# Attention masks on VectorE: the pos mask of two steps in one instruction

## What was changed

The pos masks of both steps of a pair are made by one instruction, at the front of the pair, and `neg_masks` of the pair follows at once. It reads the signs of both steps, so the sign buffer has four steps: the two new ones lie in the memory of `w_hl`, which the first stage is done with. VectorE makes its sign tile two steps ahead, the gather moves from the fourth to the fifth step of a head, and GpSimd's wait follows it. The first four steps are made as before.

```diff
+            more_sign = w_hl[:].rearrange("p l k c -> p (l k c)")[:, 0:SIGNS * G * R // 2].bitcast(i8).rearrange("p (s t n) -> p s t n", s=SIGNS, t=G)
+
+            def sign_of(s):
+                return (sign if s < RING + SIGNS or s // UPS % 2 == 0 else more_sign)[:, s % SIGNS]
...
-            GATHER_AT = 3
+            GATHER_AT = 4
...
+            def sign_free(s):
+
+                return s - SIGNS + 1 if s < RING + SIGNS else max(s // UPS - 1, RING // UPS) * UPS
...
-                        pool.wait_ge(pos_ready, (h + 1) * GROUPS + GATHER_AT + 1)
+                        pool.wait_ge(masks_ready, (h + 1) * GROUPS + GATHER_AT + 2)
...
                     if s >= SIGNS:
-                        act.wait_ge(pos_ready, s - SIGNS + 1)
+                        act.wait_ge(pos_ready, sign_free(s))
+                    if s == RING + SIGNS:
+                        act.wait_ge(h_done, MT)
...
-                        dve.wait_ge(pos_ready, s - SIGNS + 1)
+                        dve.wait_ge(pos_ready, sign_free(s))
+                    if s == RING + SIGNS:
+                        dve.wait_ge(h_done, MT)
...
+                def pos_masks(s):
+
+                    two, g = slice(s % RING, s % RING + UPS), s % GROUPS
+                    signs_of = sign if s // UPS % 2 == 0 else more_sign
+                    if s < GROUPS:
+                        dve.wait_ge(near_ready, (s + UPS) * G)
+                    dve.wait_ge(masks_used, s + UPS - RING)
+                    dve.wait_ge(sign_dve, s + UPS)
+                    dve.wait_ge(sign_act, s + UPS)
+                    nc.vector.scalar_tensor_tensor(out=pos[:, two].rearrange("p r t n -> p (r t n)").bitcast(u32),
+                                                   in0=signs_of[:].rearrange("p r t n -> p (r t n)").bitcast(u32), scalar=POS * EACH_BYTE,
+                                                   in1=near[:, g * G:(g + UPS) * G, :].rearrange("p t n -> p (t n)").bitcast(u32),
+                                                   op0=ALU.bitwise_xor, op1=ALU.bitwise_and).then_inc(pos_ready, UPS)
...
                 signs(RING)
+                signs(RING + 1)
                 low_pos(1)
...
-                    pos_mask(s)
+                    if s % UPS == 0:
+                        pos_masks(s)
+                        neg_masks(s + UPS - 1)
                     if h >= 1 and g == GATHER_AT:
                         gather(h - 1)
...
-                    if s + 1 < STEPS:
-                        signs(s + 1)
+                    if s + UPS < STEPS:
+                        signs(s + UPS)
                     if made and s % UPS == 0:
                         weigh_pos(u)
-                    if s % UPS == UPS - 1:
-                        neg_masks(s)
                     if s > RING and s % UPS == 0 and u - 1 < UNITS:
                         low_pos(u - 1)
```

More of the change, by code:

```diff
@@ L426, in sign_tile @@
                     h, g = divmod(s, GROUPS)
-                    last = nc.scalar.activation(sign[:, s % SIGNS, t, :], s1_b[:, h % 2, :], ACT.Sign,
+                    last = nc.scalar.activation(sign_of(s)[:, t, :], s1_b[:, h % 2, :], ACT.Sign,
                                                 bias=s2p[:, 0, g * G + t, h:h + 1])
@@ L556, in signs @@
                     for t in range(dve_tiles(s)):
-                        last = nc.vector.tensor_scalar(sign[:, s % SIGNS, t, :].bitcast(u8), s1_b[:, h % 2, :],
+                        last = nc.vector.tensor_scalar(sign_of(s)[:, t, :].bitcast(u8), s1_b[:, h % 2, :],
                                                        s2p[:, 1, g * G + t, h:h + 1], float(BOTH), ALU.is_lt, ALU.mult)
@@ L574, in pos_mask @@
                     dve.wait_ge(sign_act, s + 1)
-                    nc.vector.scalar_tensor_tensor(out=words(pos, s % RING), in0=words(sign, s % SIGNS), scalar=POS * EACH_BYTE,
+                    nc.vector.scalar_tensor_tensor(out=words(pos, s % RING), in0=sign_of(s).rearrange("p t n -> p (t n)").bitcast(u32), scalar=POS * EACH_BYTE,
                                                    in1=near_words(s), op0=ALU.bitwise_xor,
                                                    op1=ALU.bitwise_and).then_inc(pos_ready, 1)
+                def pos_masks(s):
[10 more added lines that the diff above has]
+                                                   op0=ALU.bitwise_xor, op1=ALU.bitwise_and).then_inc(pos_ready, UPS)
                 def neg_mask(s):
```

## What the kernel has to compute

```python
h = jnp.einsum('ni,hif->hnf', x, W)
s1 = jnp.einsum('hnf,hf->hn', h, a1)
s2 = jnp.einsum('hnf,hf->hn', h, a2)
scores = jax.nn.leaky_relu(s1[:, :, None] + s2[:, None, :], negative_slope=ALPHA)
scores = jnp.where(adj[None] > 0, scores, NEG_BIG)
att = jax.nn.softmax(scores, axis=-1)
out = jnp.einsum('hnm,hmf->hnf', att, h)
...
x = _layernorm(x + jax.nn.elu(out), axis=-1)
```

## The kernel as it stood

| what | us |
|---|---|
| time, median of 3 runs | 453.73 (453.3 to 454.44) |
| the profiled execution: its time, its span | 453.12, 449.9 |
| busy in the span: VectorE, TensorE, ScalarE | 415.8, 405.7, 346.8 |
| the first pos mask of the loop (step 4) starts at | 162.87 |
| the last gather starts its last instructions at | 426.5 |
| a join (L602), mean | 0.694 |
| an instruction of the gather (L628, four per head with L634), median | 0.556 |
| starts of 12 matmuls of one tile and side, each after the other | 302.78, 303.47, 304.15 |
| TensorE waiting for neg (L589) from 200 to 435 | 3.8 |
| ScalarE waiting for pos (L576) from 200 to 435 | 3.5 |

### Profiler output for the unedited kernel

The page is one execution under the profiler, slowest core; times in us unless marked ns, Lnnn a source line. Parts: engine busy times, 40 slices in busy tenths (PEclk is TensorE's granted clock), DMA queues, the critical chain, the costliest instruction groups (busy, mean ns, idle before and its releaser), DMA issues. The chain is left out here.

```text
span 449.9 us, 13421 instructions; the slowest of 8 cores (446.2 to 449.9 us)
## 1 busy us (share of the span) xinstructions
PE 405.7 (90%) x5569; PEld 330.2 (73%) x5569; DVE 415.8 (92%) x716; ACT 346.8 (77%) x513; POOL 26.6 (6%) x33
## 2 busy tenths in 40 slices
PE   3879999999999979999999999999999999999800
PEld 0334444444444579999999999999999999999800
DVE  3789999899997999999999999999999999999890
ACT  4134554668876569999999999999999999999320
POOL 0000000000000000020020020020020020030010
PEclk9989999999999999999999999999999999999965
DMA  7777899988995452311281211211211212000003
GB/s 178 221 234 234 277 297 311 301 275 293 303 311 166 156 118 40 60 27 25 62 166 27 60 27 26 62 25 27 62 26 25 62 25 51 3 1 4 1 5 143
DMA packets 47972, 53.07 MB, mean 118 GB/s; under 512 B 33008, under 2 KB 33056, under 8 KB 47904
## 3 DMA queue, kind: packets, MB, share of 16 engines
q1 hardware_dynamic: 47904, 52.13, 40.4%
HBM read 44.14 MB, written 7.99 MB: 116 GB/s over the span
## 5 line engine op out<-in xcount | busy, mean ns | idle before, releaser
L427 ACT ACTIVATE sign<-s_b,s2p 128x768 int8<-128x768 f32 x294 | 250.5, 929 | 5.3 <-DVE pos L576 5.2
L907 PE MATMUL psum<-ring,pos 128*128 128x130 f16 x2304 | 163.6, 220 | 7.2 <-DVE neg L589 3.8
L907 PE MATMUL psum<-vn,neg 128*128 128x130 f16 x2304 | 162.5, 220 | 0.0
L907 PEld LDWEIGHTS psum<-ring,pos 128*128 128x128 fp8e4 x2304 | 139.7, 97 | 9.5 <-issue 8.7
L861 PE MATMUL psum<-w_hl,ring 128*128 128x512 f16 x576 | 136.0, 388 | 11.2 <-DVE ring L506 9.7
L907 PEld LDWEIGHTS psum<-vn,neg 128*128 128x128 fp8e4 x2304 | 138.8, 98 | 0.0
L861 PEld LDWEIGHTS psum<-w_hl,ring 128*128 128x128 f16 x576 | 53.8, 99 | 73.5 <-ACT ring L389 9.6
L576 DVE SCALAR_TENSOR_TENSOR pos<-sign,near 128x768 uint32<-128x768 uint32 x96 | 91.4, 952 | 0.7 <-ACT sign L427 0.7
L409 ACT ACTIVATE vn<-big 128x520 f16<-128x520 f32 x48 | 31.1, 648 | 40.6 <-DVE big L539 40.5
L557 DVE TENSOR_SCALAR sign<-s_b,s2p 128x768 uint8<-128x768 f32 x90 | 55.7, 619 | 0.0
L589 DVE TENSOR_SCALAR neg<-pos 128x1536 uint32<-128x1536 uint32 x46 | 43.8, 953 | 0.1
(11 more groups left out here) (69 smaller groups left out, 163.9 us busy)
## 6 DMA issues: line engine op xcount, KB each, us to landing
vn<-in_x_c SPq DMA_DIRECT2D x24, 512.0 KB, 6.8
work<-in_adj_t SPq DMA_DIRECT2D x20, 384.0 KB, 6.3
adj_more<-in_adj_t SPq DMA_DIRECT2D x18, 384.0 KB, 6.9
weighed_rows<-big SPq DMA_DIRECT2D x24, 260.0 KB, 6.0
big<-weighed_rows SPq DMA_DIRECT2D x24, 260.0 KB, 3.9
s_b<-in_adj_t SPq DMA_DIRECT2D x10, 384.0 KB, 6.9
s_b<-s_rows SPq DMA_DIRECT2D x8, 384.0 KB, 4.1
vn<-in_x_own SPq DMA_DIRECT2D x6, 256.0 KB, 5.4
```

Of the source, the lines that this page charges most:

```text
L427: last = nc.scalar.activation(sign[:, s % SIGNS, t, :], s1_b[:, h % 2, :], ACT.Sign, bias=s2p[:, 0, g * G + t, h:h + 1])
L907: last = nc.tensor.matmul(acc_of(h, j, side), mask[:, s % RING, t, j * P:(j + 1) * P].bitcast(f8), values, start=first and j == rows[0], s ...
```

## Expected

VectorE set the pace before; then VectorE and ScalarE taking turns would bound it: 7.66 us a pair against 5.73, 85 us over 44 pairs, plus about 2 at the end. Forecast 541 us, 8 in 10 between 529 and 556.

## Measured

Run time went up by 21.4%.

| | us |
|---|---|
| time after, median of 4 runs | 551.53 (551.25 to 551.64) |
| time before, beside it, median of 4 runs | 454.09 (453.3 to 455.78) |
| ratio, 95% interval | 1.2139 (1.2103 to 1.2175) |
| span of the profiled execution after | 548.5 |

A forecast was written before the change was run, and what follows sets the result against it.

The forecast's parts named there:

- What decides is an order that the diff leaves alone.: ScalarE makes the high part before signs the front pos now needs, so VectorE and ScalarE take turns; 1.93 us lost per pair.
- Join and gather: Additions to a pair's 7.04 us: join 0.61 in half the pairs, gather 1.9 in one of six; 7.66 on average.
- The other way that it named: ScalarE not held by the high part, double pos at neg's rate: TensorE and ScalarE bound at about 5.5 us a pair, 446 us.
- The size of a turn: One pair's path through VectorE and ScalarE, from pos to the three signs: 7.04 us in all before join and gather.
- The duration of the double pos: VectorE's pos mask for two steps, estimated at 1.75 us from the slope between the 520-element and 768-element rows.
- The handovers: Passing results between VectorE and ScalarE within a pair's path, put at 0.06 us in all.
- 5.73 us a pair before: Mean pair of the kernel before, 46 pairs from 162.87 to 426.5 us, the base for the loss per pair.
- the last two pairs and the work behind them: The ending two pairs, which make no unit, were to lose about 2 us more.
- Taking an instruction away is worth little.: One mask instruction fewer per pair on VectorE gains little: neighbours already overlap, 0.95 us pos starting its successor 0.87 later.
- VectorE sets the pace.: In the mask stage before, VectorE is busy 49.97 of 50 us, ScalarE 49.43 and TensorE 49.33; VectorE bounds.
- A lower clock of TensorE as a further cost: On the high side, TensorE's clock could fall in its new gaps and cost more; no size given.

## Afterwards

### Why the prediction was right, and which term was too small

**Main cause, shown.** The time rose by 97.4 us because VectorE and ScalarE began to take turns. The double pos at the front of a pair reads the signs of both steps. ScalarE makes those of the second step behind the high part of a unit, and that high part waits for VectorE's weighing, which stands behind the masks of the pair before. In a pair that makes a unit VectorE then idled about 2 us for the signs and ScalarE 1.65 to 3.53 us for the weighing (VectorE 1.46 to 2.14; pairs from 280 to 330 us). With the two jobs swapped on ScalarE alone the changed kernel took 468.17 us instead of 551.53: 82 of the 97 us. With one pos mask per step again and all else of the change kept, ScalarE's order too, it took 464.87 us, and VectorE did not wait for signs. With the high part put two steps earlier in ScalarE's order in the kernel before, and no part of the change, that kernel took 576.18 us. So neither the other sign buffer nor the moved gather makes the loss, but an order in which each engine waits for the other in every pair.

**"What decides is an order that the diff leaves alone."** The forecast was that ScalarE makes the high part ahead of signs that pos now needs at once, and that the two engines so take turns. Right, and the forecast of the path was right instruction by instruction: pos, neg, sign, weighing, high part, three signs, pos. Join and gather added to it as forecast, because they stand between pos and the weighing: 7.86 us in a pair with a join (282.21 to 290.07) and 9.13 in one with the gather (305.16 to 314.29), against 7.24 without either. The other way that it named, a ScalarE that the high part does not hold and a double pos at the rate of neg (0.95 us), did not come: the high part waited in nearly every pair, and the double pos took 1.76 us.

**The size of a turn: the term that was too small.** It was put at 7.04 us without join and gather and measured 7.24. The duration of the double pos was right, 1.76 us against an estimated 1.75. The handovers were not: neg starts 0.11 us after the end of pos where 0.03 was assumed, and pos starts 0.13 us after ScalarE's last sign has ended, again for 0.03. The mean turn was 7.87 us (164.60 to 511.00, 44 turns) against 7.66. 44 times 0.21 us is 9.2 us of the 10.5 us by which the time, 551.5, lies above the forecast 541; the loop also began 1.7 us later.

Two further terms were off and nearly offset each other. The forecast set the turn against 5.73 us a pair before, an average over 46 pairs that also held the work behind the last pair; from pos to pos the same 44 pairs had taken 5.60 us (162.87 to 409.22), so a turn cost 2.27 us more than before, not 1.93. On the other side the last two pairs and the work behind them, up to the last gather, took 2.6 us less than before (16.83 and 14.25), where about 2 more were forecast.

**"Taking an instruction away is worth little."** It was worth less than that: with the turn gone, by the swap on ScalarE, the kernel was still 15.4 us slower than before. The forecast saw that neg must now wait for pos. It did not see that pos, too, stood right behind a sign that it reads. In the swapped kernel the wait of neg cost 0.20 us a pair, and that of pos 0.28 us in 38 of 46 pairs (in the others something else stands between the sign and pos), against a saving of 0.07 from the merge (two steps of 0.87 before, one of 1.67 to an instruction that need not wait). That makes 0.36 us of the 0.41 by which a pair, 5.98 us, was longer than the 5.57 before. When a sign was put between pos and neg, and weighing and low part between the last sign and pos, 14 of the 15.4 us went and 454.09 us were left, 1.0 us over before. So the merged mask by itself gained nothing here.

**"VectorE sets the pace."** This premise holds only in part, and it bears on that: in the kernel before ScalarE, too, needs 5.48 us from one high part to the next with no wait between, of 5.57 us that a pair takes, and in the kernel with VectorE's order spaced 5.50 to 5.59. An instruction less on VectorE had about 0.1 us a pair to win at most. This is read from the traces; no run made ScalarE's work shorter.

The Trainium skill bears on the duration of the double pos and on the waits of neg and pos. "VectorE: DVE Perf Modes", section on the TRN2 errata, gives (N+151)/0.96 ns for a `tensor_tensor` add of N fp32 elements; for N = 1,536 that makes an estimate of 1,757 ns. The trace agrees for another operation: the 32-bit mask instruction took 1,759 ns. The Trainium skill's same page, section on the DRAIN that can't be avoided, reports that eight copies with a semaphore after each took as long as eight with one only after the last, and its section of rules for kernel authors says to minimize the count of instructions, not of semaphores. The traces here differ where the next instruction waits for the last one's result: neg started 1.87 us after pos in the changed kernel, and with VectorE's order spaced an instruction that did not read pos started 1.67 us after it. The measurement decides.

**A lower clock of TensorE as a further cost.** The forecast named this on the high side. The granted clock did fall, from 0.97 to 0.93 in the mean of the core and from 1.00 to 0.86 between 280 and 330 us, but nothing shows that it cost time. The matmuls of one tile and side, twelve at a time, after a gap (timeline, TensorE's rows: start, duration):

```profile
300.89 0.84 PE L935 MATMUL psum<-ring,pos 128*128 128x130 f16 x12 [2.23 <-DVE neg L616]
...
301.57 0.88 PE L935 MATMUL psum<-vn,neg 128*128 128x130 f16 x12
...
302.25 1.50 PE L935 MATMUL psum<-ring,pos 128*128 128x130 f16 x12
...
303.55 1.51 PE L935 MATMUL psum<-vn,neg 128*128 128x130 f16 x12
...
304.85 1.24 PE L935 MATMUL psum<-ring,pos 128*128 128x130 f16 x12
...
305.92 0.84 PE L935 MATMUL psum<-vn,neg 128*128 128x130 f16 x12
```

TensorE had idled 2.23 us and ran at 0.68 us per twelve; then it took 1.30 at a granted clock of 0.50 (302.25 to 304.85, the lower of its two levels, 1.2 instead of 2.4 GHz), and at 305.92 it was at full pace again. The pos that followed, at 305.16, is put down to TensorE in the trace, which ended the fourth twelve at 305.06. But ScalarE's signs had ended at 305.03 (302.47 + 2.56), and pos started 0.13 us after them, as at 321.53 where it waited for ScalarE alone; the pair took 7.24 us like the one at 314.29.

### What to carry to other kernels

When an instruction is moved to the front of a loop body and takes in more inputs, follow each new input back through the program order of the engine that makes it: if that engine has a job ahead of it which waits for something later in the same loop body, the two engines can come to take turns, however full both were before. Whether they do depends on how soon the reader needs the input: with the pos masks made step by step, the same order on ScalarE cost VectorE no wait. The remedy may be two lines on the engine whose order the change did not touch; swapping them gave back 82 of 97 us here. And merging two instructions is worth only their fixed part, 0.07 us here, which a next instruction that reads the result at once takes back: put something else between.

### What was not expected of the hardware

On VectorE an instruction that does not read the last result started about 0.08 us before the end of the one ahead of it (sign to weighing, 0.53 us for a duration of 0.61). One that reads it started later than the end by unequal amounts: 0.11 us for neg behind pos, 0.20 us for pos behind a sign, where pos has three semaphores to wait for. Semaphores that are already met cost nothing there: in the kernel with VectorE's order spaced the same pos, with the same three, started 0.08 us before the end of the low part ahead of it (309.33 and 309.41). Whether the number of those not yet met makes the difference was not tried.
